# Reordering the evacuations, the weight splits and the slot-0 products of a gated mixture-of-experts kernel

**Trace summary.** One profiled execution on the slowest core, in us unless ns is written; L12 is line 12 of the kernel. 1 busy time (PEld: TensorE's weight loads), 2 busy tenths in 40 slices (PEclk: granted clock), 3 DMA queues, 4 the chain that ended last, 5 costly groups with the idle time before them and its releaser, 6 DMA issues.

```text
span 335.7 us, 6287 instructions
## 1 busy us (share of the span) xinstructions
PE 307.9 (92%) x1601; PEld 233.3 (69%) x1602; DVE 242.4 (72%) x347; ACT 146.6 (44%) x147; POOL 184.1 (55%) x167
## 2 busy tenths in 40 slices
PE   4688999999979999999999999999999999999930
PEld 1233444786867888887888888888888888888820
DVE  2869999988798688599889576963559646963530
ACT  3769898945451911475447017410155006410110
POOL 5647535201002687687777557866548754876430
PEclk9999999979995999999999999999999999999985
DMA  6999945797674289899999978996449974365323
GB/s 215 414 409 386 401 184 170 272 379 256 242 267 174 80 275 327 203 278 349 402 355 338 385 209 193 328 343 174 79 132 340 298 198 110 93 137 113 60 81 62
DMA packets 19918, 81.49 MB, mean 243 GB/s; under 512 B 4160, under 2 KB 4160, under 8 KB 15808
## 3 DMA queue, kind: packets, MB, share of 16 engines
q1 hardware_dynamic: 12560, 58.76, 46.4%
q0 software_dynamic: 7200, 22.55, 29.1%
q10 hardware_dynamic: 144, 0.01, 0.0%
HBM read 62.43 MB, written 18.87 MB: 242 GB/s over the span
## 4 chain that ended last, share of the span: by engine, by line
PE 63%; DVE 15%; POOL 5%; DMA 5%; issue 4%; ACT 4%; DVEq 1%; ACTq 0%; SPq 0%; POOLq 0%
PE ps L1462 50%; POOL y_rows L510 4%; PE ps L1185 3%; PE ps_y L1214 3%; DVE w_lo L967 2%; DMA y_rows<-y_scratch,gidx 2%; DVE st L784 2%; PE ps_q L1242 2%; DMA stage<-in_ctx_dram 2%; PE ps_s L1238 2%; PE ps L1306 2%; DVE xt L840 2%; ACT u8c L569 1%; PE ps L1318 1%; POOL out_dram L532 1%
## 5 line engine op out<-in xcount | busy, mean ns | idle before, releaser
L510 POOL DMA_INDIRECT y_rows<-y_scratch,gidx x84 | 112.9, 1344 | 32.7 <-issue 25.0
L1462 PE MATMUL ps<-w_hi,yT_hi 128*128 x288 | 88.8, 389 | 0.8 <-DVE w_lo L967 0.8
L1462 PE MATMUL ps<-w_hi,yT_lo 128*128 x288 | 88.7, 389 | 0.0
L1462 PE MATMUL ps<-w_lo,yT_hi 128*128 x288 | 88.6, 389 | 0.0
L967 DVE TENSOR_TENSOR w_lo<-stage,w_hi 128x2048 f32 (+1 forms) x32 | 72.3, 2281 | 5.5 <-ACT w_hi L707 5.1
L698 ACT ACTIVATE yT_hi<-ps_y 128x1024 fp32r<-128x1024 f32 x21 | 21.6, 1027 | 123.7 <-PE ps L1462 69.3
L1462 PEld LDWEIGHTS ps<-w_hi,yT_hi 128*128 128x128 f32 x288 | 53.9, 188 | 12.5 <-issue 1.2
L1462 PEld LDWEIGHTS ps<-w_hi,yT_lo 128*128 128x128 f32 x288 | 54.1, 188 | 11.2
L1462 PEld LDWEIGHTS ps<-w_lo,yT_hi 128*128 128x128 f32 x288 | 54.1, 188 | 11.2
L532 POOL DMA_INDIRECT out_dram<-res,sidx x20 | 33.4, 1672 | 45.2 <-DVE res L1101 32.1
L707 ACT ACTIVATE w_hi<-stage 128x2048 f32 (+1 forms) x28 | 51.9, 1908 | 14.3 <-DMA stage<-in_L_ffn_W_e_dram 9.2
(11 more groups left out here) (200 smaller groups left out, 297.1 us busy)
## 6 DMA issues: line engine op xcount, KB each, us to landing
stage<-in_L_ffn_W_e_dram SPq DMA_DIRECT2D x32, 1024.0 KB
stage<-in_ctx_dram SPq DMA_DIRECT2D x16, 512.0 KB, 11.3
xt<-in_x_dram SPq DMA_DIRECT2D x8, 512.0 KB, 11.1
y_scratch<-y SPq DMA_DIRECT2D x8, 512.0 KB, 5.9
out_dram<-xt SPq DMA_DIRECT2D x8, 512.0 KB, 4.4
bias<-in_L_ffn_b_e_dram SPq DMA_DIRECT2D x8, 512.0 KB, 5.2
y_rows<-y_scratch,gidx POOLq DMA_INDIRECT x84
out_dram<-res,sidx POOLq DMA_INDIRECT x20
```

The costliest lines, as they stand in the source:

```text
L510: pool.indirect_dma_start(out=y_rows[q][:, b * QD:(b + 1) * QD], out_offset=None, in_=y_quarters[:, :], in_offset=bass.IndirectOffsetOnAxi ...
L1462: last = pe.matmul(ps[q][:, h * 512:(h + 1) * 512], lhs[q][:, k, :], w[:, bass.ds(woff + k * D + h * 512, 512)], start=(k == 0 and lhs is ...
```

**Starting point.**

- time, median of 3 runs: 337.36 us (336.63 to 337.47)
- the profiled execution's own time: 337.47 us
- its span in the profile: 335.7 us
- mean granted TensorE clock: 0.963
- TensorE matmul busy: 307.9 us (92%), 1601 instructions
- VectorE busy: 242.4 us (72%)
- ScalarE busy: 146.6 us (44%)
- GpSimd busy: 184.1 us (55%)

**Task.**

```python
q1, q2 = fake_quant(layernorm(x), x1_scale, x1_zp), fake_quant(ctx_4096, x2_scale, x2_zp)
x = x + tanh(g_xattn[0]) * matmul(q1, q2)            # x: (2, 512, 1024), ctx: (2, 1024, 1024)
y = layernorm(x)
logits = y @ W_gate + b_gate                          # 8 experts
_, top_idx = top_k(logits, 2)
y_all = relu(einsum('bsd,edh->bseh', y, W_e) + b_e)   # W_e: (8, 1024, 1024), float32
x = x + tanh(g_ffn[0]) * take_along_axis(y_all, top_idx[..., None], axis=2).mean(axis=2)
```

**Change tried.** Four things move; no operation on data is added.

- VectorE ahead of the loop: `split_lo(3, ...)` of expert 0 moves from the chain of `positions(1)` to behind the schedule table, `split_lo1(0)` goes ahead of `evacuate_lo(1)`, and `evacuate_lo(0)` moves up behind `second_rows()`.
- TensorE in slot 0: two of the eight k-steps of the first product (hi x hi) come after `place_second()`, rows lo x weights hi comes before the last two k-steps of rows hi x weights lo, and the wait for chunk 3 of the lo weights is the last one.
- The loop on VectorE: the fourth chunk's split comes before the bias and the result of the slot; the row evacuation comes at the head of the next step, not at the end of this one.
- The loop on ScalarE: the row evacuation and `pick_rows` come at the head of the next step, ahead of the weight splits. The evacuation for slot 3 ahead of the loop goes away on both engines.

```diff
--- before.py
+++ after.py
@@ -735,19 +735,17 @@
             evacuate_hi(2, yT_hi[0])
             act.wait_ge(s_tab, 1)
             pick_rows(0, act.value_load(tab[0:1, COL + 4:COL + 5], min_val=0, max_val=(E + 1) * SPE - 1))
-            act.wait_ge(s_mm, 2)
-            evacuate_hi(3, yT_hi[1])
-            pick_rows(1, act.value_load(tab[0:1, COL + 5:COL + 6], min_val=0, max_val=(E + 1) * SPE - 1))
 
             def step(slot, q, turn):
+                act.wait_ge(s_mm, slot)
+                settle(act)
                 nxt = (entry(act, PACK, slot, PACK_MAX) >> 3) & (E - 1)
+                evacuate_hi(slot + 1, yT_hi[1 - q])
+                pick_rows(1 - q, entry(act, COL, slot + 3, (E + 1) * SPE - 1))
                 with act.If(nxt > 0):
                     for c in range(NCH):
                         split_hi(c, nxt & 1, nxt * 16 + 16)
-                act.wait_ge(s_mm, slot + 1)
-                settle(act)
-                evacuate_hi(slot + 2, yT_hi[q])
-                pick_rows(q, entry(act, COL, slot + 4, (E + 1) * SPE - 1))
+                act.nop()
 
             slots(act, step)
 
@@ -1032,12 +1030,12 @@
             read_rowsums(1)
             select(1)
             sign(1)
-            split_lo(3, 4, slice(3 * CW, 4 * CW))
             positions(1)
             first_onehot(1)
             slot_matrix(1)
             make_onehot(4)
             second_rows()
+            evacuate_lo(0, yE_lo)
             make_onehot(5)
             make_onehot(6)
             make_onehot(7)
@@ -1068,7 +1066,6 @@
             dve.wait_ge(s_idx_ps, 1)
             link(dve.tensor_copy(tokens[:, :], ps_i))
             dve.scalar_tensor_tensor(tok_abs[:, :], tokens[:, :], -1.0, tokens[:, :], ALU.mult, ALU.max).then_inc(s_abs, 1)
-            evacuate_lo(0, yE_lo)
 
             link(dve.tensor_tensor(sc[:, 0], slot_no, starts, ALU.is_equal))
             link(dve.tensor_tensor(sc[:, 1], sc[:, 0], per_expert(iota_f[:, 1:E]), ALU.mult))
@@ -1103,13 +1100,14 @@
             def split_lo1(c):
                 split_lo(c, NCH + c + 1, slice(WSZ + c * CW, WSZ + (c + 1) * CW))
 
+            split_lo(3, 4, slice(3 * CW, 4 * CW))
+            split_lo1(0)
             evacuate_lo(1, yT_lo[1])
             dve.wait_ge(s_bias[0], 16)
             dve.wait_ge(s_mm, 1)
             add_bias(0, 0)
             dve.wait_ge(s_free, 3)
             weigh(0, fl(W0))
-            split_lo1(0)
             split_lo1(1)
             turn_rows(0, 1)
             evacuate_lo(2, yT_lo[0])
@@ -1121,20 +1119,20 @@
             add_bias(1, 0)
             dve.wait_ge(s_free, 4)
             weigh(1, fl(W1))
-            evacuate_lo(3, yT_lo[1])
 
             def step(slot, q, turn):
                 pack = entry(dve, PACK, slot, PACK_MAX)
                 expert, nxt, col = pack & (E - 1), (pack >> 3) & (E - 1), pack >> 6
+                evacuate_lo(slot + 1, yT_lo[1 - q])
+                dve.wait_ge(s_el, slot + 2)
                 def split_some(first, end):
                     with dve.If(nxt > 0):
                         for c in range(first, end):
                             split_lo(c, nxt * NCH + c + 1, bass.ds((nxt & 1) * WSZ + c * CW, CW))
 
                 split_some(0, NCH // 2)
-                dve.wait_ge(s_el, slot + 2)
                 turn_rows(q, turn + 1)
-                split_some(NCH // 2, NCH - 1)
+                split_some(NCH // 2, NCH)
                 for b in range(2):
                     with dve.If((expert & 1) == b):
                         dve.wait_ge(s_bias[b], ((expert + 2) >> 1) * 16)
@@ -1146,8 +1144,6 @@
                 add_bias(q, expert & 1)
                 dve.wait_ge(s_free, slot + 3)
                 weigh(q, weight[:, bass.ds(col, 1)])
-                evacuate_lo(slot + 2, yT_lo[q])
-                split_some(NCH - 1, NCH)
 
             slots(dve, step)
 
@@ -1306,7 +1302,7 @@
                         last = pe.matmul(ps[q][:, h * 512:(h + 1) * 512], lhs[:, k, :],
                                          w[:, k * D + h * 512:k * D + (h + 1) * 512],
                                          start=(k == 0 and w is w_hi and lhs in (yE_hi, yT_hi[1])),
-                                         stop=(k == KT - 1 and lhs in (yE_lo, yT_lo[1])))
+                                         stop=(k == KT - 1 and (lhs is yT_lo[1] or (lhs is yE_hi and w is w_lo))))
                 return last
 
             def place_rows(g, first, end):
@@ -1419,8 +1415,9 @@
             pe.wait_ge(s_eh, 1)
             products(0, yE_hi, w_hi, 0, 2)
             counts(1)
-            products(0, yE_hi, w_hi, 2, KT)
+            products(0, yE_hi, w_hi, 2, 6)
             place_second()
+            products(0, yE_hi, w_hi, 6, KT)
             place_rows(0, 2, TPB)
             pe.wait_ge(s_lo, 3)
             products(0, yE_hi, w_lo, 0, 2)
@@ -1428,17 +1425,16 @@
             products(0, yE_hi, w_lo, 2, 4)
             place_rows(1, 6, NT)
             products(0, yE_hi, w_lo, 4, 6)
-            pe.wait_ge(s_lo, 4)
-            products(0, yE_hi, w_lo, 6, 7)
+            pe.wait_ge(s_el, 1)
+            products(0, yE_lo, w_hi, 0, 2)
             pe.wait_ge(s_abs, 1)
             for b in range(NQ):
                 last = pe.matmul(ps_r[:, b * E * SPE:(b + 1) * E * SPE], spread[:, b, :], tok_abs[:, :], start=True, stop=True)
             last.then_inc(s_spread, 1)
-            products(0, yE_hi, w_lo, 7, KT)
-            pe.wait_ge(s_el, 1)
-            products(0, yE_lo, w_hi, 0, 2)
+            products(0, yE_lo, w_hi, 2, KT)
             turn_first(1)
-            products(0, yE_lo, w_hi, 2, KT).then_inc(s_mm, 1)
+            pe.wait_ge(s_lo, 4)
+            products(0, yE_hi, w_lo, 6, KT).then_inc(s_mm, 1)
 
             pe.wait_ge(s_qidx, 1)
             pe.wait_ge(s_eh, 2)
```

**Effect.** New time over old: 1.0106, so slower.

The kernel became slower: 340.92 us (median of 4 runs, 340.27 to 341.72) against 337.11 us (336.63 to 337.47) for the kernel before, a ratio of 1.0106 (95% interval 1.007 to 1.0142). Four more executions of the changed kernel are on record, the profiled one among them: 338.89 to 341.71 us. The profiled execution of the changed kernel has a span of 339.0 us, that of before 335.7 us. Where a time in this document is given with a ratio, the ratio leaves out executions that ran disturbed and lay well above the others of the same kernel.

What follows compares the result with a forecast made beforehand. The prediction took TensorE to bound the kernel from about 90 us on. With the clock held, 3.6 + 0.7 - 0.8 + 0.8 = 4.3 us won gave 333.1 us, with a range of 331.2 to 336.2 us.

Steps and rivals of the forecast that it cites:

- a 0.8 us wait: In the loop, TensorE's wait at 155 us: splitting chunk 3 before the result is read takes it away, 0.8 us won.
- all other moves in the loop: In the loop: the moves besides chunk 3's split only cross the loop's edge and cost nothing.
- VectorE has slack: Whole kernel: only TensorE's work ahead of the loop and its 0.8 us wait can move the end; VectorE and ScalarE have slack.
- 3.6 us for the clock: Ahead of the loop, from about 99 us: 16 products lose about 3.6 us at 1.2 GHz, won if the clock holds.
- the idle time: Ahead of the loop: TensorE's 1.03 us without work until the slot matrix R falls to perhaps 0.3 us, 0.7 us won.
- the late split: End of slot 0: chunk 3's split, now last, may keep TensorE waiting 0.8 us.
- 1.7 and some 3 us: Ahead of the loop: slot matrix R comes about 1.7 us earlier, the row numbers are ready some 3 us earlier.
- the gathers: Ahead of the loop: with row numbers ready some 3 us earlier, the gathers should come earlier too.
- 6 in 10: Ahead of the loop: the chance given that the clock holds with products between the two groups of small matmuls.
- The sum for a fallen clock: Whole kernel, with the clock fallen as before: about 1.5 us won, 335.9 us.
- the other sum: Whole kernel, with the clock held: 3.6 + 0.7 - 0.8 + 0.8 = 4.3 us won, 333.1 us.
- The other side: Slots 4 and 5: earlier weight loads collide with gathers, TensorE waits 5 us or more, clock falls, 339 us; chance slower 0.06.

**Why the prediction was wrong.**

The prediction was 333.1 us, with a range of 331.2 to 336.2 us; the kernel took 340.92 us against 337.11 us before.

- **The main cause is the loop's new order, on VectorE.** The prediction said that splitting chunk 3 ahead of the bias takes away a 0.8 us wait, and that all other moves in the loop only cross its edge and cost nothing. The first half held, the rest failed. With the new loop alone, the part ahead of it as before, the kernel took 341.99 us against 337.43 us (ratio 1.0139, 1.0082 to 1.0197): TensorE waited 2.79 us for the rows of a slot at 171.5 us, and the granted clock was 0.66 over 171 to 176 us. The changed kernel shows the same, 2.88 us at 171 us. The new loop moves work on ScalarE as well, which was not run by itself; in that trace ScalarE's part of these rows was done 5 us before VectorE came to its own.
- **Why the rows were late.** The prediction said that VectorE has slack. Over the span it has (72% busy), but not where two steps in a row split a whole expert's weights: one such step is 4 splits of 2.28 us, a turn of 1.25, bias and weighing of 1.21 and 0.75, and a row evacuation of 1.22 us, 13.6 us in all, while TensorE starts two matmuls every 0.454 us and needs 10.9 us for the 48 of a slot. Which work comes first then decides. In the step that ends near 170 us the next slot needs its rows at its first matmul, and chunk 3 of the weights only in the last quarter of its products, 8.2 us later (three quarters of 10.9 us); the change put chunk 3 first. In the step before it was the other way: the 0.78 us wait at 155.8 us stands ahead of the last quarter of a slot, and there chunk 3 was needed before the next rows. So one move took away a wait of 0.78 us for weights and made one of 2.88 us for rows.
- **Two parts of it.** With only chunk 3's split moved ahead, and the evacuations left where they were, the row wait was 1.54 us, the clock held, and the time was 1.0037 (0.9994 to 1.0081) of before, no clear change. The other 1.25 us of the 2.79 us, a difference of two profiled executions, goes with the rest of the new loop. With the evacuation at the head of the step VectorE stood 0.70, 0.59 and 0.23 us around the evacuations, 1.5 us in all, on the way to the late rows. Ahead of 16 row evacuations between 130 and 300 us it was idle for 7.7 us in the changed kernel, with no releaser in the profile; in the kernel before only 1.4 us, all of it for the rows' upper parts. I read that as the loop's branch, the table look-up and its register work at the head of the step, which is not shown; a kernel with one look-up, one branch and one split more at the head had 18.3 us ahead of 15 evacuations. The 0.59 us behind the evacuation may be another thing: the new order waits for the evacuation right behind it, and the same gap of 0.60 us, one step earlier, has VectorE's own evacuation as its releaser. Which of these costs most was not tried.
- **The lower clock was a second price of the wait.** Behind the 2.88 us the clock is 0.66 for 5 us, 1.7 us more. The books close with it: 2.7 us ahead at the end of slot 1, less 2.07, plus 0.78, less 2.88 and 1.7 us, makes 3.2 us behind at the end.
- **Ahead of the loop the signs were right and the sizes too large, and the gain was given back at slot 2.** The prediction added 3.6 us for the clock and 0.7 us for the idle time and took off 0.8 us for the late split, 3.5 us won on TensorE. In the changed kernel's profile slot 1 was done at 122.2 us in place of 124.9 us; 0.44 us of that was there before the changed part began, so it won 2.3 us. The idle time was gone and the late split cost 0.46 us, but the clock fell earlier (0.50 over 94 to 96 us), where the first four products took 1.79 us and not 1.17 us. The slot matrix came 1.3 us earlier and the first gather 2.05 us earlier, both with that 0.44 us in them, where the prediction said 1.7 and some 3 us. The rows of slot 2 were turned only at 120.2 us, against 120.7 us before, and TensorE waited 2.07 us. With this part alone and the loop of before, the kernel took 338.24 us against 337.80 us, a ratio of 1.0 (0.9968 to 1.0032).
- **Why the gathers did not follow,** as the prediction said they should. The moved splits, back to back on VectorE, stood over the issuing of the gather, and four gathers took 7.7 us where they had taken 4.7 us; two added subtractions of the same form over the kernel before's gather gave the same 7.7 us at a DMA share of 0.17. And the loads that wait for those splits came later (the last one of expert 1 at 110.1 us, not 97.5 us) or earlier (the first ones of expert 2 at 112.4 us, not 118.8 us), both into the gather's time: the DMA share over 112 to 116 us was 1.01, before 0.37. With expert 2's loads held back and the issuing as slow, the rows were turned at most 9.7 us after the first gather's issue, not 12.3 us, and slot 2 did not wait; but then slot 3 did, 5.76 us.
- **Whether the clock holds is not decided by the change alone.** The prediction gave 6 in 10 that it holds ahead of the loop. All four profiled executions with the old order on TensorE ahead of the loop had a clock of 0.50 to 0.64 over the stretches from 98 to 108 us. Of the four with the new order one fell there as well (0.60 and 0.54 over 100 to 108 us, with the loop of before), one did not fall at all (loads held back), and two fell earlier and were up again by 97 us (the changed kernel, and the one with chunk 3 put back behind the rows). What decides between these stays open. The sum for a fallen clock, 1.5 us won, left out the 0.8 us for the late split that the other sum took off, without a reason.
- **The other side** was named as loads that collide with gathers, at 339 us with a chance of 0.06. The measured 340.92 us is near that figure by another path: the collision came, but at slot 2, where it only took the gain; the loss came from VectorE's order, which the prediction did not have.

**What to carry to other kernels.**

Where an engine is busy longer per step than the bound engine, even in a few steps only, order its work by when each result is first read, and look at every such step: here 2.3 us of work that was needed 8 us later was put ahead of work that was needed at once, because in the step before it had been the more urgent of the two. An engine's busy share over the whole span does not show this; add up one full step and set it against the step of the bound engine. And before a split or a load is moved to another time, look at what is issued and what lands there.

**What the runs showed of the hardware.**

- An indirect gather on GpSimd takes 0.94 to 1.00 us when VectorE does nothing beside it, and also under VectorE's transposes and row evacuations, which read at most one input from SBUF. Under a weight split, a subtraction of two SBUF tensors, 29 gathers took 2.29 us in the mean and up to 3.04 us in the changed kernel, and 29 took 2.05 us in the kernel before (durations from the timelines of GpSimd, sorted by whether a split ran beside them, be it for a part of the gather only). A gather that is still going when a split ends is over 0.8 to 0.9 us later: 110.86 us behind a split that ends at 110.03 us, 113.07 us behind one that ends at 112.24 us. Two splits back to back can cost a gather one or both: issued 0.11 us after the first of them it took 3.00 us in the changed kernel and 5.21 us, to 0.83 us behind the second, in the kernel with chunk 3 put back behind the rows.
- The Trainium skill, in "SBUF — State Buffer", section "SBUF: two separate sides", says that VectorE and GpSimd take turns at a shared pair of SBUF interfaces for whole instructions, and that a VectorE operation with two SBUF inputs is among those that hold it, against a GpSimd operation that reads SBUF. A gather takes its row numbers from SBUF, so by that rule it would wait until the split is over, and the traces agree: 0.95 us alone, mostly 1.9 to 3.0 us under a split with its end 0.8 us behind the split's, no change under the transposes and evacuations.
- The granted clock behind a wait of TensorE in the profiled executions: it stayed at 1.00 behind 1.54, 1.76, 1.87 and 2.07 us, and fell to 0.50 (1.2 GHz) for some 3 to 7 us around and behind 1.97, 2.41, 2.79, 2.88, 4.96 and 5.76 us. The 1.97 and 2.07 us show that the length of the wait alone does not tell.
- With the part ahead of the loop changed and the loop as before, nine executions fall in two groups: those with a mean clock of 0.975 or more took 336.41 to 338.0 us, and those of 0.965 to 0.966 took 338.47 to 339.01 us. Of the kernel before, 19 executions took 336.22 to 336.88 us at 0.968 to 0.981, and 337.79 to 339.39 us at 0.960 to 0.965. So clock and time go together between executions of one program, by 1 us and more, and a difference of that size between two kernels needs several executions of each.
